# Weighted segment sums of a graph network: larger steps in layer one, another split between two engines in layer two, and the carry as an addition

**Profile.** The page is one execution under the profiler, slowest core; times in us unless marked ns, Lnnn a source line. Parts: engine busy times, 40 slices in busy tenths (PEclk is TensorE's granted clock), DMA queues, the critical chain, the costliest instruction groups (busy, mean ns, idle before and its releaser), DMA issues. The chain is left out here.

```text
span 11072.6 us, 100386 instructions
## 1 busy us (share of the span) xinstructions
PE 4389.2 (40%) x23132; PEld 2373.7 (21%) x23132; DVE 6424.5 (58%) x15258; ACT 2789.2 (25%) x5562; POOL 7904.7 (71%) x7620
## 2 busy tenths in 40 slices
PE   2556772000233333310011999999971111111162
PEld 2445552000222222200011333333320000000031
DVE  7998883063555555528963999999971111111164
ACT  0001220041011111003741666666640000000053
POOL 3777777767677777775977777777757777777716
PEclk9999999999999999999999999999985555555585
DMA  6524443151222222233651222222211111111164
GB/s 246 188 28 92 110 109 55 21 163 50 70 65 63 67 65 63 67 131 125 238 173 30 38 40 39 39 39 41 41 26 31 40 38 38 40 38 38 38 233 153
DMA packets 799429, 887.88 MB, mean 80 GB/s; under 512 B 569978, under 2 KB 682371, under 8 KB 782497
## 3 DMA queue, kind: packets, MB, share of 16 engines
q1 hardware_dynamic: 533552, 500.93, 15.3%
q0 software_dynamic: 231360, 151.58, 7.7%
q10 hardware_dynamic: 34320, 233.60, 5.7%
HBM read 485.01 MB, written 412.47 MB: 81 GB/s over the span
## 5 line engine op out<-in xcount | busy, mean ns | idle before, releaser
L505 POOL DMA_INDIRECT net_g_st<-tab,net_g_ix x1568 | 1661.3, 1059 | 521.7 <-issue 498.3
L505 POOL DMA_INDIRECT sort_g_st<-table_rows,sort_g_ix x1568 | 1482.7, 946 | 635.9 <-issue 509.6
L1245 POOL DMA_INDIRECT perm<-pm_buf,pm_ix x1568 | 1523.8, 972 | 527.0 <-issue 496.8
L505 POOL DMA_INDIRECT z_g_st<-tabB,z_g_ix x1568 | 1516.7, 967 | 512.7 <-issue 498.9
L1485 DVE TENSOR_TENSOR net_pr<-net_pp,net_hk 128x1024 f32<-128x1024 f32 x1176 | 1411.9, 1213 | 193.9 <-PE net_pp L1591 125.4
L452 PE MATMUL pm_rk_look<-pm_rk_run_sb,pm_rk_oh_hi_t 98*128 98x128 f32 x1568 | 571.3, 488 | 1174.0 <-DVE pm_rk_before L409 1158.8
L1888 DVE TENSOR_TENSOR z_g_st<-z_a,z_g_st 128x896 f32<-128x896 f32 x56 | 61.5, 1098 | 1604.2 <-DMA z_g_st<-tabB,z_g_ix 1604.2
L1591 PE MATMUL net_pp<-net_fT,wall 32*128 32x512 f32 x4704 | 898.4, 644 | 32.0 <-DVE net_pr L1485 30.0
L1923 PE MATMUL z_p<-z_g_st,z_one 128*1 128x448 f32 x224 | 175.4, 937 | 1726.2 <-DVEq L1889 1726.2
L1600 PE MATMUL net_py<-net_pr,sel 128*32 128x512 f32 x4704 | 768.3, 614 | 0.7 <-ACT net_o L1741 0.7
L472 ACT COPY pm_rk_run_sb<-run 98x128 f32<-98x128 f32 x784 | 208.7, 266 | 1880.7 <-PE run L449 1546.9
(11 more groups left out here) (462 smaller groups left out, 12072.5 us busy)
## 6 DMA issues: line engine op xcount, KB each, us to landing
rowsS<-ws_row SPq DMA_DIRECT2D x56, 1848.0 KB
fill_d<-sort_zero ACTq DMA_DIRECT2D x17, 3136.0 KB
sort_rk_krow<-key_rows ACTq DMA_DIRECT2D x56, 896.0 KB
pm_rk_krow<-key_rows ACTq DMA_DIRECT2D x56, 896.0 KB
unpack_in<-perm SPq DMA_DIRECT2D x8, 3724.0 KB
ws_in<-perm SPq DMA_DIRECT2D x56, 532.0 KB
fill_s<-sort_zero ACTq DMA_DIRECT2D x9, 3136.0 KB
pm_in<-fill_d SPq DMA_DIRECT2D x56, 504.0 KB
```

What stands on the lines that cost most here:

```text
L505: g.indirect_dma_start(S.st[k][:, j, :], None, S.table, bass.IndirectOffsetOnAxis(ap=S.ix[k][:, j:j + 1], axis=0)).then_inc(S.s_rows[k], 16)
L1245: g.indirect_dma_start(out, bass.IndirectOffsetOnAxis(ap=ix[k][:, j:j + 1], axis=0), buf[k][:, j, :], None).then_inc(s_put[k], 16)
```

**Old kernel.**

| | before |
|---|---|
| time, median of 3 (range) | 11047.85 us (11040.89 to 11049.11) |
| profiled execution, its own time / its span | 11074.53 us / 11072.6 us |
| POOL busy over the span | 7904.7 us (71%) |
| DVE busy over the span | 6424.5 us (58%) |
| ACT busy over the span | 2789.2 us (25%) |
| layer one, mean of one: POOL product (L1106) | 2532 ns, x56 |
| layer one: DVE carry copy (L1124), scan (L1129) | 1158 ns, 2152 ns, x56 each |
| layer one: ACT turn (L1147), keep (L1140) | 1867 ns, 935 ns |
| layer one, 2337 to 2349 us: shortest and longest carry copy | 0.22 us, 1.88 us |
| layer two: ACT turn (L1147), keep (L1140) | 6931 ns, 944 ns |
| layer two, 2 stages from 5310 us: DMA at its busiest | 516 GB/s |

**Computes.**

```python
# layer one: weights per edge, then the sum of the weighted rows of each destination
ex = jnp.exp(e - m[dst])
denom = segment_sum(ex, dst, N)
out = segment_sum(h[src] * (ex / denom[dst])[:, None], dst, N)          # 32 features

# layer two: four heads
e = jnp.exp(e - seg_max.T[:, src])                                       # [4, edges]
att = e / segment_sum(e.T, src, n).T[:, src]
msg = att[:, :, None] * hp[:, dst, :]
out = segment_sum(msg per head, src, n).mean(axis=0) + bias
```

**Patch.** In layer one a step covers 56 edges instead of 28 (`CH = 2 * SG`), so there are 28 steps; its 33 columns are scanned in two runs of 17 and 16. In layer two the step stays at 28 edges; POOL computes only the first 16 of the 32 features of the fourth head, and DVE the other 16. In both, the loaded rows have four buffers instead of two, a load waits for DVE's stage as well as for POOL's, and the carry is no longer a copy from `acc` to `acc` but an addition of `acc` and a zero that is read from PSUM (`keep[k][:, 0, 0:1]`).

```diff
--- before.py
+++ after.py
@@ -1051,15 +1051,19 @@
 def weighted_sums(nc, K, name, O, rows, Win, ex, W, out):
 
 
-    CH, WO, F1, NBUF = SG, W * (D + 1), D + 1, 4
+    CH, WO, F1, NBUF = SG if W == HEADS else 2 * SG, W * (D + 1), D + 1, 4
     per = W + 1
-    quads = STAGES // NBUF
+    stages = EC // CH
+    quads = stages // NBUF
+    runs = [(w * F1, (w + 1) * F1) for w in range(W)] if W == HEADS else [(0, F1 // 2 + 1), (F1 // 2 + 1, F1)]
+    KF = runs[0][1]
     with phase(nc, name) as ph:
-        inp = [ph.sb(f"in{k}", [P, CH, Win]) for k in range(2)]
+        inp = [ph.sb(f"in{j}", [P, CH, Win]) for j in range(NBUF)]
         acc = [ph.sb(f"acc{k}", [P, WO, CH + 1]) for k in range(NBUF)]
         row = [ph.sb(f"row{k}", [P, CH, WO]) for k in range(2)]
-        keep = [ph.ps(f"keep{k}", [P, F1, CH + 1]) for k in range(2)]
-        s_in, s_row, s_out = ([ph.sem(f"{x}{k}") for k in range(2)] for x in ("in", "row", "out"))
+        keep = [ph.ps(f"keep{k}", [P, KF, CH + 1]) for k in range(2)]
+        s_row, s_out = ([ph.sem(f"{x}{k}") for k in range(2)] for x in ("row", "out"))
+        s_in = [ph.sem(f"in{j}") for j in range(NBUF)]
         s_terms, s_keep, s_acc, s_own, s_z = (ph.sem(x) for x in ("terms", "keep", "acc", "own", "z"))
         with nc.Block() as block:
 
@@ -1067,10 +1071,13 @@
             def _(sp):
                 def load(i, j):
 
-                    k, t = j % 2, i * NBUF + j
+                    t = i * NBUF + j
                     sp.wait_ge(s_terms, per * t + per)
-                    sp.dma_start(inp[k][:].rearrange("p c w -> p (c w)"),
-                                 rows.rearrange("(p c) -> p c", p=P)[:, bass.ds(t * (CH * Win), CH * Win)]).then_inc(s_in[k], 16)
+                    sp.nop(nofuse=True)
+                    sp.wait_ge(s_acc, t + 1)
+                    sp.nop(nofuse=True)
+                    sp.dma_start(inp[j][:].rearrange("p c w -> p (c w)"),
+                                 rows.rearrange("(p c) -> p c", p=P)[:, bass.ds(t * (CH * Win), CH * Win)]).then_inc(s_in[j], 16)
 
                 def store(i, j):
 
@@ -1090,21 +1097,22 @@
                 for j in range(NBUF):
                     store(quads - 1, j)
                 for k in range(2):
-                    sp.wait_ge(s_out[k], 16 * (STAGES // 2) + 16)
+                    sp.wait_ge(s_out[k], 16 * (stages // 2) + 16)
 
             @block.gpsimd
             def _(g):
-                g.sem_inc(s_terms, 2 * per)
+                g.sem_inc(s_terms, NBUF * per)
                 with g.Fori(0, quads) as i:
                     for j in range(NBUF):
                         k, t = j % 2, i * NBUF + j
                         n = i * 2 + j // 2
-                        g.wait_ge(s_in[k], 16 * n + 16)
+                        g.wait_ge(s_in[j], 16 * i + 16)
                         g.wait_ge(s_row[k], n + 1)
                         g.wait_ge(s_acc, t + 1)
                         for h in range(W):
-                            g.tensor_tensor(acc[j][:, h * D:(h + 1) * D, 1:], inp[k][:, :, 0:D].rearrange("p c d -> p d c"),
-                                            ex[:, h, bass.ds(t * CH, CH)].unsqueeze(1).to_broadcast([P, D, CH]), ALU.mult).then_inc(s_terms, 1)
+                            d = D if h < HEADS - 1 else D // 2
+                            g.tensor_tensor(acc[j][:, h * D:h * D + d, 1:], inp[j][:, :, 0:d].rearrange("p c d -> p d c"),
+                                            ex[:, h, bass.ds(t * CH, CH)].unsqueeze(1).to_broadcast([P, d, CH]), ALU.mult).then_inc(s_terms, 1)
                         g.tensor_copy(acc[j][:, W * D:WO, 1:], ex[:, :, bass.ds(t * CH, CH)]).then_inc(s_terms, 1)
 
             @block.vector
@@ -1117,16 +1125,22 @@
                 st.settle()
                 v.sem_inc(s_z, 1)
                 with v.Fori(0, quads) as i:
-                    st.loop(i, NBUF * (W + 1))
+                    st.loop(i, NBUF * (len(runs) + (2 if W == HEADS else 1)))
                     for j in range(NBUF):
                         k, t = j % 2, i * NBUF + j
-                        v.wait_ge(s_terms, per * t + 3 * per)
-                        st.did(v.tensor_copy(acc[j][:, :, 0], acc[j - 1][:, :, CH]))
+                        if W == HEADS:
+
+                            v.wait_ge(s_in[j], 16 * i + 16)
+                            v.wait_ge(s_row[k], i * 2 + j // 2 + 1)
+                            st.did(v.tensor_tensor(acc[j][:, W * D - D // 2:W * D, 1:], inp[j][:, :, D // 2:D].rearrange("p c d -> p d c"),
+                                                   ex[:, W - 1, bass.ds(t * CH, CH)].unsqueeze(1).to_broadcast([P, D // 2, CH]), ALU.mult))
+                        v.wait_ge(s_terms, per * t + (NBUF + 1) * per)
                         v.wait_ge(s_keep, t + 1)
+                        st.did(v.tensor_tensor(acc[j][:, :, 0], acc[j - 1][:, :, CH], keep[k][:, 0, 0:1].to_broadcast([P, WO]), ALU.add))
                         st.settle()
-                        for w in range(W):
-                            x = acc[j][:, w * F1:(w + 1) * F1, :].rearrange("p f c -> p (f c)")
-                            st.did(v.tensor_tensor_scan(x, keep[k][:].rearrange("p f c -> p (f c)"), x, 0.0, ALU.mult, ALU.add))
+                        for f0, f1 in runs:
+                            x = acc[j][:, f0:f1, :].rearrange("p f c -> p (f c)")
+                            st.did(v.tensor_tensor_scan(x, keep[k][:, 0:f1 - f0, :].rearrange("p f c -> p (f c)"), x, 0.0, ALU.mult, ALU.add))
                         st.settle()
                         v.sem_inc(s_acc, 1)
                 st.end_loop(quads)
@@ -1137,7 +1151,7 @@
                 def wide_keep(t, k):
 
                     act.wait_ge(s_acc, t + 2)
-                    act.copy(keep[k][:, :, 1:], O.keep[:, bass.ds(t * CH, CH)].unsqueeze(1).to_broadcast([P, F1, CH])).then_inc(s_keep, 1)
+                    act.copy(keep[k][:, :, 1:], O.keep[:, bass.ds(t * CH, CH)].unsqueeze(1).to_broadcast([P, KF, CH])).then_inc(s_keep, 1)
 
                 def turn_back(i, j):
```

**Predicted.** It took POOL to bind layer two and DVE layer one, with transfers binding layer one after the change. Savings of 25 us in layer two and 32 us in layer one sum to 57 us: 10991 us, range 10958 to 11022 us.

**After the run.** The edit hardly moved the run time (+0.18%).

| | before | changed |
|---|---|---|
| time, median (13 runs each) | 11048.72 us | 11065.15 us |
| lowest to highest | 11039.33 to 11054.37 us | 11058.78 to 11084.27 us |
| profiled execution: its own time / its span | 11074.53 / 11072.6 us | 11064.27 / 11062.6 us |
| layer-one phase | 213.7 us | 187.2 us |
| layer-two phase | 598.7 us | 632.3 us |

The changed kernel takes 1.0018 times the time of before, 95% interval 1.0010 to 1.0027: 16 us more. 57 us less was forecast. A phase is counted here from POOL's first product to the gather that repairs the row ends. The two profiled spans alone would mislead: the profiled execution of before spent about 20 us more in stages that the change does not touch.

A forecast was written before the change was run, and what follows sets the result against it.

The forecast's parts named there:

- the exclusion: Layer two: DVE's half product, reading two SBUF inputs, excludes POOL's products and gives back 0.5 us to POOL's stage.
- DVE 9.45 us: Layer two, DVE's stage: scans 8.3, half product 0.5, carry 0.3 and semaphores 0.35 us.
- The half product's own size: Layer two: DVE gains 448 elements, 0.51 us at the rate of the 1568-element product.
- The carry was put at 0.3 us: Layer two, DVE: with one input in PSUM the carry add takes 0.3 us; the copy took 1.62 us, 1.3 us waiting.
- not 25: Layer two's saving: 55 stages at 0.45 us each, 25 us, with a stage of 9.8 us against 10.25 us.
- Layer one was put at 6.0 us a double step: Layer one: 27 double steps at 6.0 us, 162 against 200 us, less 6 us for longer ends, saves 32 us.
- the new bound: Layer one: transfers then bind, an estimated 5.4 us a double step; with the chain store, turn, keep, scan 6.0 us.
- the way to slower that the forecast named: Layer two's stage becomes 10.9 us (+36 us), layer one 7.2 us a double step (+4 us): 11088 us; slower, chance 0.02.

The follow-up runs named there:

- the seven: The seven profiles of changed kernels in this study; their span outside the two phases is 10232.0 to 10243.1 us, mean 10238 us.

**Why the forecast of 57 us less was wrong.**

**What decided.** The change moved half of the fourth head's product from POOL, which bound layer two, to DVE, and made DVE the bound: its stage is four scans 8.28 us, the half product 1.78 us, the carry 0.39 us and gaps, measured 10.89 us against 10.27 us before. 0.83 us of the half product's 1.78 us is no work (undisturbed it takes 0.95 us). DVE's product reads two inputs in SBUF and waits until the POOL product that is running has ended: in all 54 stages in which it met one, it ended 0.73 to 0.79 us after that product. With the half product put back to POOL the layer-two phase was 595.1 instead of 632.3 us. With the half product on DVE, but its second input a zero read from PSUM in place of the weights, it took 0.96 us in every stage, the stage 9.93 us and the phase 578.6 us (both kernels ran once). With the loads one stage earlier POOL started its stage 0.11 to 0.12 us before the half product in three stages of four; it took 2.86 us in the mean, and the kernel 80 us more than before, 11121 us. With the same loads and POOL made to start after it, it took 0.95 us in nearly all stages, and the kernel 31 us less than before, 11016 us. The main cause of the loss is this hold between two engines.

The Trainium skill, "SBUF — State Buffer", section "Who interferes with whom", says that a DVE instruction with two SBUF inputs contends with a GpSimd (here POOL) instruction that reads SBUF, that the loser blocks fully, and that the order of issue decides who loses. The traces agree: 0.95 us with DVE first, 3.16 us with POOL first by 0.11 us, and nothing lost with one input in PSUM.

**The step that failed.** The forecast knew of the exclusion, but charged it to POOL alone, as 0.5 us, and gave DVE none: "DVE 9.45 us". The hold costs whoever comes second. DVE comes once a stage, POOL runs products of 2.55 us nearly without a break, so DVE is the one that is likely to wait, and DVE had become the fuller engine. The profile of before had shown such a wait on DVE's side: the carry copy's real 0.3 us took 1.62 us in layer two, and in 55 of its 56 stages it ended 0.14 to 0.16 us after the end of the POOL product that it had met. The forecast took this wait out with the copy and did not put it back with the product.

**The half product's own size.** It was put at 0.51 us, at the 1.14 ns per element of a contiguous 1568-element product. It takes 0.95 us when nothing holds it, 2.1 ns per element. Part of this is a fixed amount per instruction: two contiguous additions of 33 and 132 elements in the repair of the row ends took 0.19 and 0.30 us on DVE, which gives 0.16 us and 1.03 ns per element, and so an estimated 0.62 us for 448 contiguous elements. The other 0.33 us is beyond that. The rows are read at a stride of 152 bytes. The carry additions took 0.22 us for 33 elements at a stride of 228 bytes and 0.39 us for 132 at 116 bytes, 1.7 ns per element, about the rate of the half product beside its fixed part. The Trainium skill, "SBUF — State Buffer", section "Door 1: The DMA port swizzle", says that SBUF has 16-byte lines and that an access that crosses to a new line pays a penalty. These rates go the same way, but no run here changed the stride alone, and the carry copy of before, at a stride of 116 bytes, took 0.20 us for 33 and 0.29 us for 132 elements where nothing held it, 0.9 ns per element. So the cause of the higher rate is not shown. With only one of the two inputs in SBUF the time was the same.

The carry was put at 0.3 us and takes 0.39 us, and the gap after the scans is 0.35 us in three stages of four and 0.86 us in the fourth, at the turn of the loop, not 0.35 us always. In the two kernels in which nothing, or nearly nothing, holds the half product, DVE's stage is 10.05 us (DVE first) and 9.93 us (with the PSUM operand, where the gap is 0.22 and 0.72 us), instead of 9.45 us. So a half product that never waited would have saved 0.2 to 0.35 us of 10.27 us a stage, 12 to 19 us and not 25.

**Why the wait came in nearly every stage.** Loads now wait for the end of a DVE stage and land 4.2 us after they are issued; POOL then starts, 5.1 us after that end in one stage, and runs three products, 7.5 us, while DVE reaches its half product 11 us after that end: within POOL's third product in 50 of the 56 stages. From the end of a scan at 5300.41 us to the load's landing and POOL's start at 5305.47, the end of the third product at 5313.00, the half product, carry and scans until 5322.35 us, two stages take 21.9 us, 11.0 us each. That this ring sets the period is read from the timeline and not shown by a run: loading earlier broke the ring, but put POOL's start just ahead of DVE's product, which was worse (11.98 us a stage).

**What was right.** Layer one was put at 6.0 us a double step and a saving of 32 us; it took 6.20 us, and the phase 26.5 us less (by itself 29 us by phase, 22 us timed). As far as the waits show, the new bound was also named rightly: the chain of store, turn, keep and scan. ACT waited 48 us for the store of its row buffer to land, and DVE 48 us for the flags that ACT widens behind that turn. That the addition with a PSUM operand is not held was right too: 372 to 406 ns in all of layer two's stages, where the copy took up to 2.6 us. And the way to slower that the forecast named, a layer-two stage of 10.9 us because DVE's product waits for POOL's, is what happened (10.89 us); slower was given a chance of 0.02, and only the gain of layer one kept its cost down to 16 us in all. That the figure was met is in part luck: the path had a full product waited out in every stage, and the wait was 0.83 us in the mean, with the larger work and gaps making up the rest. A wait for a full product in three stages of four, as with the earlier loads, gave 11.98 us.

**The sum, as measured.** Layer one -26.5 us, layer two +33.6 us, together +7 us by the profiled phases; the two parts timed alone -22 and +36 us, together +13 us; the whole change timed +16 us. The difference of 9 us between phases and timed runs is within the 25 us over which the changed kernel's own runs spread, and no stage was found for it.

**What to carry to other kernels.**

Before work is moved from a full engine to its neighbour, add up the neighbour's new stage with the moved work at the rate of its own access pattern, and ask whether the moved instruction can be held by what the first engine is running. In this kernel a short instruction with two SBUF inputs on DVE beside long POOL products cost its own time plus the rest of the product that it met, and once it was held through eight products. A second input in PSUM freed it, and a semaphore that let the short one start first was worth more than an earlier load. A duration in the trace that varies with nothing in its operands (0.29 to 2.60 us for one copy of 132 elements) was here a wait. Having only one SBUF input was not enough to be free of it: the copy had only one and was held, while the addition with one in SBUF and one in PSUM was not. So before an instruction is put in the place of a waiting one, ask whether it can be held in the same way.

**What the runs showed that was not expected.**

- Giving POOL its data earlier made the kernel 80 us slower than the kernel before, where the changed one is 16 us slower: the two engines then started at the same event, POOL won by 0.11 to 0.12 us in three stages of four and by 0.62 us in the fourth, and the hold rose from part of a product to nearly a whole one.
- The hold is not always over with the product that DVE meets. In the kernel with layer two alone changed, one half product stood for 18.38 us, through eight POOL products with only the copy of the weights between them. It happened in one stage of one profile, and its cause is open.
- The DVE product of 448 strided elements takes 0.96 us with one input in SBUF and 0.95 us with two: its 2.1 ns per element do not come from the second input.
- With the PSUM operand the granted TensorE clock of the whole run was 0.619 and not 0.888, and the time was still the shortest of all, 10996 us: its span outside of the two phases was 10232 us, at the low end of the seven. The operand does not explain the clock: 2 of the 13 executions of the changed kernel had 0.617 and 0.618 too, at 11084.27 and 11061.05 us, the others 0.888 or 0.889. What sets it stays open.
